# Whole-group stores, one-hot matrices built by comparison, and a first edge layer in halves

### What is the reference?

```python
# layer 0: messages from dst to src (and the other way)
feat_out = h @ W_out + b_out
a_out = segment_sum(feat_out[dst] * ow[:, None], src, num_segments=N)
# layer 1: weights of each edge from its 16 attributes
r = silu(edge_rbf @ M1)
r = silu(r @ M2)
r = silu(r @ M3)
tpw = (r @ M4).reshape(-1, 4, C)
```

### What was edited?

The one-hot matrices are no longer transposed. The destinations of all edges are written once, as numbers, to a row in HBM; two DMAs per quad bring 256 of them each into all 128 partitions, and VectorE compares them there with the bucket's base plus the partition's number, which gives the transposed one-hot matrix at once. The transposes on TensorE and the copies of their results on ScalarE go. The MLP's result is stored by one DMA per group of 8 columns, not by four of two columns. The first layer's four products take 64 rows of contraction each, in the two halves of the array and in two PSUM banks, in place of 128 rows. The small operations on records go from seven to four per quad, and source and inner weight are kept side by side in one table. VectorE prepares a quad after moving the MLP's results out, not before.

```diff
@@ -430,6 +431,7 @@
         self.layer, self.acted = s.sems("mlp_layer", 3), s.sems("mlp_acted", 3)
         self.rows_loaded, self.stored = s.sems("mlp_rows_loaded", 2), s.sems("mlp_stored", self.OUT)
         self.low, self.high = K.ps[4], K.ps[5]
+        self.first = K.psum[:, 0:2, 0:2 * P].rearrange("p b (j t) -> p b j t", t=P)
         self.weight_part = K.psum[:, 6:8, 0:DIM]
...
@@ -442,15 +444,16 @@
 
     def pe_attr(self, pe, g, k):
         pe.wait_ge(self.attr_ready, g + 1)
-        if not (isinstance(g, int) and g == 0):
-            pe.wait_ge(self.acted[0], g)
         self.nc.tensor.transpose(self.low[:, 0:EP], self.attr[:, k % 2, :],
                                  self.K.ident[0:EP, 0:EP]).then_inc(self.turned, 1)
 
     def pe_layer1(self, pe, g):
         pe.wait_ge(self.attrT_ready, g + 1)
-        for j in range(4):
-            ins = self.nc.tensor.matmul(self.low[:, j * P:j * P + EP], self.m1[:, j, :], self.attrT, start=True, stop=True)
+        for j in range(2):
+            for half in range(2):
+                rows = slice(half * C, half * C + C)
+                ins = self.nc.tensor.matmul(self.first[:, half, j, 0:EP], self.m1[rows, 2 * half + j, :],
+                                            self.attrT[rows, :], start=True, stop=True)
         ins.then_inc(self.layer[0], 1)
 
...
-    def act_store(self, act, g, k, p):
-        act.wait_ge(self.evacuated, g * 4 + p + 1)
+    def act_store(self, act, g, k):
+        act.wait_ge(self.evacuated, g * 4 + 4)
         act.wait_ge(self.noted, g + 1)
-        act.dma_start(self.table[:, bass.ds(g * self.GROUP + 2 * p, 2), :],
-                      self.out[k % self.OUT][:, 2 * p:2 * p + 2, :]).then_inc(self.stored[k % self.OUT], 16)
+        act.dma_start(self.table[:, bass.ds(g * self.GROUP, self.GROUP), :],
+                      self.out[k % self.OUT]).then_inc(self.stored[k % self.OUT], 16)
 
...
-        self.nc.scalar.activation(self.hid[0].rearrange("p (j t) -> p j t", t=EP),
-                                  self.low.rearrange("p (j t) -> p j t", t=P)[:, :, 0:EP],
+        self.nc.scalar.activation(self.hid[0].rearrange("p (b j t) -> p b j t", b=2, t=EP), self.first[:, :, :, 0:EP],
                                   ACT.Silu).then_inc(self.acted[0], 1)
...
@@ -736,14 +741,15 @@
 
         out_row = take(RING, QUAD, WROW)
         rec = take(RECS, QUAD, REC)
-        which = take(2, QUAD, P)
+        dst_wide = take(WIDE, 2, PAIR)
         whichT = take(2, QUAD * P)
-        src_all, local_all, iw_all = take(CHUNKS), take(CHUNKS), take(CHUNKS)
-        valid, shift = take(RECS, QUAD), take(RECS, QUAD)
+        ids, local_all = take(CHUNKS, 2), take(CHUNKS)
+        shift = take(RECS, QUAD)
         place_i = take(RECS, QUAD).bitcast(I32)
 
         zero = s.sb("zero", [P, 2 * WROW])
...
@@ -813,7 +821,12 @@
                     if not first:
                         sp.wait_ge(spread_out, (n - RECS + 1) * QUAD)
                         hold(sp)
+                    if not (first and h < WIDE):
+                        sp.wait_ge(matched, n - WIDE + 1)
+                        hold(sp)
                     for p, off in enumerate(offsets(nc, sp, K, n * QUAD)):
+                        sp.dma_start(dst_wide[:, h % WIDE, p, :], lanes_bc(dst_row[bass.ds(off, PAIR)])).then_inc(
+                            wide_loaded[h % WIDE], 16)
                         sp.dma_start(rec[:, h, 2 * p:2 * p + 2, :],
                                      records[bass.ds(off, PAIR), :].rearrange("(p c) w -> p c w", c=2)).then_inc(rec_loaded[h], 16)
...
@@ -877,6 +891,7 @@
             order = Chain(dve, step, link.n)
             order(TS(W.key_i, src_i, 7, None, ALU.arith_shift_right))
             order(nc.vector.tensor_copy(W.key, W.key_i))
...
@@ -908,40 +924,39 @@
                 r = h % RECS
                 n = i * QUADS + h
                 here = bass.ds(i * SLOTS + QUAD * h, QUAD)
+                dve.wait_ge(wide_loaded[h % WIDE], LOAD * (QUADS // WIDE) * i + LOAD * (h // WIDE + 1))
+                if not (isinstance(i, int) and i == 0 and h < 2):
+                    dve.wait_ge(spread, n * 2 - 2)
+                TT(whichT[:, h % 2, :].rearrange("p (a m e) -> p a m e", m=2, e=P), dst_wide[:, h % WIDE, :, :].rearrange(
+                    "p a (e m) -> p a m e", m=2), bc(K.base[:, here].rearrange("p (a m) -> p a m", m=2).unsqueeze(3), [P, 2, 2, P]),
+                   ALU.is_equal).then_inc(matched, 1)
                 dve.wait_ge(rec_loaded[r], LOAD * (QUADS // RECS) * i + LOAD * (h // RECS + 1))
                 if not (isinstance(i, int) and i == 0 and h < RECS):
                     dve.wait_ge(sent[h % RING], SENT * (QUADS // RING) * i + SENT * (h // RING - 1))
-                TT(local_all[:, here], rec[:, r, :, R_DST], K.base[:, here], ALU.subtract).then_inc(localised, 1)
-                nc.vector.tensor_copy(src_all.bitcast(I32)[:, here], rec[:, r, :, R_SRC].bitcast(I32))
-                nc.vector.tensor_copy(iw_all[:, here], rec[:, r, :, R_IW])
-                TT(shift[:, r, :], rec[:, r, :, R_PLACE], K.dump[:, (h * QUAD) % DUMPS:(h * QUAD) % DUMPS + QUAD],
-                   ALU.subtract).then_inc(stepped, 1)
+                nc.vector.scalar_tensor_tensor(local_all[:, here], rec[:, r, :, R_DST], K.lane[:, :], K.base[:, here],
+                                               ALU.add, ALU.subtract).then_inc(localised, 1)
+                nc.vector.tensor_copy(ids[:, here, :].bitcast(I32), rec[:, r, :, R_SRC:R_IW + 1].bitcast(I32))
                 dve.wait_ge(localised, n + 1)
-                TT(which[:, h % 2, :, :], bc(K.count[:, 0:P].unsqueeze(1), [P, QUAD, P]),
-                   bc(local_all[:, here].unsqueeze(2), [P, QUAD, P]), ALU.is_equal).then_inc(matched, 1)
-                TS(valid[:, r, :], local_all[:, here], float(P), None, ALU.is_lt).then_inc(stepped, 1)
-                dve.wait_ge(stepped, n * 3 + 2)
-                TT(shift[:, r, :], shift[:, r, :], valid[:, r, :], ALU.mult).then_inc(stepped, 1)
-                dve.wait_ge(stepped, n * 3 + 3)
-                TT(place_i[:, r, :], shift[:, r, :], K.dump[:, (h * QUAD) % DUMPS:(h * QUAD) % DUMPS + QUAD],
-                   ALU.add).then_inc(prepared, 1)
+                nc.vector.scalar_tensor_tensor(shift[:, r, :], local_all[:, here], float(P),
+                                               K.dump[:, (h * QUAD) % DUMPS:(h * QUAD) % DUMPS + QUAD],
+                                               ALU.is_ge, ALU.mult).then_inc(stepped, 1)
+                dve.wait_ge(stepped, n + 1)
+                TT(place_i[:, r, :], shift[:, r, :], rec[:, r, :, R_PLACE], ALU.max).then_inc(prepared, 1)
 
             def ahead(i, h, n):
                 return (i, h + n) if h + n < QUADS else (i + 1, h + n - QUADS)
 
             def turn(i):
                 for h in range(QUADS):
-                    j, q = ahead(i, h, 2)
-                    if not isinstance(j, int) or j < LAPS_X:
-                        if not (isinstance(j, int) and j == 0 and q < 2):
-                            dve.wait_ge(turned, j * QUADS + q - 1)
-                        prepare(j, q)
                     k = h // 2
                     if more(i, k, 0):
                         for p in (0, 1) if h % 2 == 0 else (2, 3):
                             mlp.dve_evacuate(dve, i, k, p)
                         if h % 2 and more(i, k, 4):
                             mlp.dve_attr(dve, i, k + 4)
+                    j, q = ahead(i, h, 2)
+                    if not isinstance(j, int) or j < LAPS_X:
+                        prepare(j, q)
 
...
@@ -974,6 +989,9 @@
                                  scale=1.0 / NODES).then_inc(col_sd, 1)
             act.wait_ge(h_ready, 1)
             act.dma_start(tiles_of(h), y[:, :, :]).then_inc(h_written, 16)
+            act.wait_ge(dst_ready, 1)
+            act.dma_start(dst_row[0:EDGES].rearrange("(p c) -> p c", p=EP), W.spare).then_inc(dst_written, 16)
+            act.dma_start(dst_row[EDGES:EDGES + PAIR].rearrange("(p c) -> p c", p=1), far_row[:, :]).then_inc(dst_written, 16)
             for t in range(TILES):
...
 
-            def turn_out(i, h):
-                act.wait_ge(turned, i * QUADS + h + 1)
-                nc.scalar.activation(whichT[:, h % 2, :], K.ps[h % 2][:, :], ACT.Copy).then_inc(turned_out, 1)
-
             def spread_of(i, h, p):
                 n = i * QUADS + h
                 if p == 0:
+                    act.wait_ge(prepared, n + 1)
                     if not (isinstance(i, int) and i == 0 and h < RING):
                         act.wait_ge(sent[h % RING], SENT * (QUADS // RING) * i + SENT * (h // RING))
                     nc.scalar.activation(out_row[:, h % RING, :, DIM], rec[:, h % RECS, :, R_LOCAL], ACT.Copy)
@@ -1007,11 +1022,6 @@
             def turn(i):
                 for h in range(QUADS):
                     k, g = h // 2, i * 8 + h // 2
-                    n = (h + 1) % QUADS
```

(96 more changed lines are left out.)

### Where does the old version spend its time?

How to read it: one execution, slowest core, us unless ns; L and a number is a source line. 1 busy time by engine, 2 the same in 40 slices (tenths; PEclk the granted TensorE clock), 3 DMA queues, 4 the chain that set the end, 5 groups by cost and what they waited for, 6 DMA issues and landing times. The chain is left out here.

```text
span 11011.5 us, 146402 instructions
## 1 busy us (share of the span) xinstructions
PE 7624.7 (69%) x30911; PEld 5356.4 (49%) x30912; DVE 6111.9 (56%) x15409; ACT 3016.7 (27%) x9318; POOL 5128.1 (47%) x5011
## 2 busy tenths in 40 slices
PE   0254888888878677777777669986777777763294
PEld 0122555555545365555665336664555555553163
DVE  2795444444434366666665233335888888876313
ACT  0001444444444300000000122222555555541021
POOL 0001555555555577777776000004777777770000
PEclk9566999999999899999999879988999999997597
DMA  5112555555555556666667320015666655663312
GB/s 201 48 40 86 165 172 168 168 170 166 171 159 165 158 197 203 205 203 202 201 204 180 133 85 27 27 39 176 192 191 191 193 189 184 189 171 95 105 34 83
DMA packets 843878, 1635.06 MB, mean 148 GB/s; under 512 B 230310, under 2 KB 426264, under 8 KB 816432
## 3 DMA queue, kind: packets, MB, share of 16 engines
q0 software_dynamic: 241296, 667.87, 20.7%
q1 hardware_dynamic: 457949, 700.83, 19.1%
q10 hardware_dynamic: 144448, 264.61, 6.9%
HBM read 1057.41 MB, written 604.22 MB: 151 GB/s over the span
## 5 line engine op out<-in xcount | busy, mean ns | idle before, releaser
L1727 POOL DMA_INDIRECT msg_got<-up,msg_index x1664 | 1826.5, 1098 | 2034.8 <-DVE msg_index L1739 1539.9
L841 POOL DMA_INDIRECT sent_rows<-exp_second_half x1664 | 1625.2, 977 | 2185.8 <-ACT exp_second_half L1004 1769.1
L1238 POOL DMA_INDIRECT pair_got<-feat_in,pair_index x1664 | 1666.6, 1002 | 554.8 <-issue 451.0
L1825 PE MATMUL psum<-msg_first,msg_same 128*128 128x256 f32 x3328 | 1102.5, 415 | 714.1 <-DVE msg_second L1764 687.7
L1806 ACT ACTIVATE msg_xsh<-msg_got,msg_row 128x64 f32<-128x64 f32 x4992 | 1237.0, 334 | 1153.2 <-DMA msg_got<-up,msg_index 1108.8
L544 DVE TENSOR_TENSOR exp_first_half<-psum,exp_second_half 125x512 f32<-125x512 f32 x800 | 553.3, 692 | 1553.9 <-PE psum L468 1550.5
L1111 PE MATMUL psum<-exp_fo,exp_second_half 128*128 x3328 | 973.3, 419 | 463.0 <-ACT exp_second_half L1004 412.0
L1314 PE MATMUL psum<-pair_got,pair_pick_in 128*128 128x256 f32 x3328 | 893.6, 415 | 561.2 <-DMA pair_got<-feat_in,pair_index 560.6
L1825 PEld LDWEIGHTS psum<-msg_first,msg_same 128*128 128x128 f32 x3328 | 641.9, 203 | 961.6 <-DVE msg_acc L1771 811.0
L1825 PE MATMUL psum<-msg_second,msg_same 128*128 128x256 f32 x3328 | 1056.1, 401 | 0.0
L1314 PEld LDWEIGHTS psum<-pair_got,pair_pick_in 128*128 128x128 f32 x3328 | 652.2, 204 | 774.8 <-DMA pair_got<-feat_in,pair_index 688.0
(11 more groups left out here) (377 smaller groups left out, 11166.6 us busy)
## 6 DMA issues: line engine op xcount, KB each, us to landing
pair_sent<-sent_rows SPq DMA_DIRECT2D x208, 1056.0 KB, 5.3
msg_row<-edge_w SPq DMA_DIRECT2D x832, 264.0 KB, 3.1
edge_w<-exp_first_half ACTq DMA_DIRECT2D x800, 257.8 KB
sent_rows<-exp_zero SPq DMA_DIRECT2D x101, 264.0 KB, 4.8
sent_rows<-exp_second_half POOLq DMA_INDIRECT x1664
pair_got<-feat_in,pair_index POOLq DMA_INDIRECT x1664, 2.8
msg_got<-up,msg_index POOLq DMA_INDIRECT x1664, 3.2
rows_dst<-in_edge_rows SPq DMA_DIRECT2D x4, 4687.5 KB, 56.8
```

The source lines that it names most:

```text
L841: nc.gpsimd.indirect_dma_start(out=sent_rows[:, :], out_offset=bass.IndirectOffsetOnAxis(ap=place_i[:, h % RECS, c:c + 1], axis=0), in_=ou ...
L1238: nc.gpsimd.indirect_dma_start(out=got[:, QUAD * h + c, :], out_offset=None, in_=feat_in[:, :], in_offset=bass.IndirectOffsetOnAxis(ap=ind ...
L1727: nc.gpsimd.indirect_dma_start(out=got[:, QUAD * h + c, :], out_offset=None, in_=table[:, :], in_offset=bass.IndirectOffsetOnAxis(ap=index ...
L1825: ins = nc.tensor.matmul(K.ps[(2 * h + p) % 8][:, 0:DIM], same[:, h % 2, c, :], terms.rearrange("p k d -> p (k d)"), start=(n == 0 and k = ...
```

### How fast was the old version?

| | |
|---|---|
| time, median of 3 | 10979.72 us (10978.47 to 11013.86) |
| profiled execution, its own time | 11013.07 us |
| its span | 11011.5 us |
| mean granted TensorE clock | 0.88 of full speed |
| PE busy | 7624.7 us (69%) |
| DVE busy | 6111.9 us (56%) |
| POOL busy | 5128.1 us (47%) |
| ACT busy | 3016.7 us (27%) |
| DMA | 1635.06 MB, mean 148 GB/s |

### What happened to the run time?

Slower: a run takes 2.6% more time than it did.

The changed kernel takes 11270.82 us (median of 4, 11254.48 to 11287.38) against 10979.09 us (median of 4): a ratio of 1.026, 95% interval 1.0232 to 1.0289, so it is slower by 2.6%. The profiled execution took 11262.03 us, its span is 11260.4 us, 248.9 us longer than before.

The account below looks back on a forecast made before the run. The prediction took ScalarE's blocked stores of edge_w to hold the expand loop: 6.4 us per quad, 0.3 less, times 416 saves 125 us, later stages unchanged, giving 10,860 us, range 10,450 to 11,150.

Parts of the forecast that it names:

- The step that failed: Expand loop: longer runs and unblocked ScalarE stores outweigh the added destination reads, giving 6.4 us per quad, 125 us in all.
- the forecast gain of 0.3: Expand loop: a quad takes 6.4 us, 0.3 less, which times 416 quads gives 125 us.
- Back-pressure of the stores: Stores of edge_w on ScalarE's queue: each waits for the bytes ahead, four occupying 10.26 of 13.4 us per two quads.
- a fixed price per DMA: Stores of edge_w: price per DMA, not per byte; a quarter of them gives 5.5 us per quad, 10,480 us; one in four.
- The removed work: Expand loop: transposes and copies taken away, 0.65 and 0.59 us per quad.
- the ceiling that the prediction gave to GpSimd: Expand loop: GpSimd's scatters need 4.9 us per quad, limiting the gain to 1.8 us per quad, 750 us.
- The way to slower: Expand loop: the stage goes by bytes, added reads crowd the stores, a quad takes 7.1 us: 11,145 us; slower had chance 0.30.

### Why was the prediction wrong?

The prediction was 10,860 us (10,450 to 11,150), a gain of 125 us; measured were 11,271 us, a loss of 292 us, 2.6%.

**The main cause.** The changed kernel brings the destinations into all partitions by two more DMAs of 128 packets per quad, on the same DMA engines as the edge stores. Without these loads, and with all else changed (the one-hot matrices are left out of its result), the kernel took 10,810 us; with them 11,271 us: the loads cost about 460 us, 4.3%. They cost this because the stores have 125 partitions and so run on five of the 16 DMA engines: ScalarE's DMAs left 130 packets each, 125 rows and five closing packets of 4 bytes, one per engine used, where a load of 128 partitions left 144, 128 and 16. With the same whole-group stores cut at partition 112, which spreads them over more engines, the changed kernel took 10,380 us with every load in place, 8% less.

**Where the mechanism lay.** The loads were paid for by packets, not by bytes. Cut from 1024 to 64 bytes per partition, with as many packets, they left the time at 11,246 us. A store packet of a whole group has 8448 bytes and takes 345 ns, one of two columns 2112 bytes and 97 ns. Suppose that an engine takes one packet of each queue in turn. The four loads of a quad then need 36 turns on each engine, up to 36 times 345 ns = 12.4 us while a store is in flight, where a quad lasts 7.6 us; before it was 18 turns of 97 ns, 1.7 us. That is an estimate from above, since a quad brings only 12.5 packets of the edge stores to an engine.

The packet records (not a view of the profile) show the turns. With no packet of ScalarE's queue in flight, some 177 load packets start per us. There are 347 us in the stretch from 2000 to 3000 us in which ScalarE's queue is at work (nine packets or more start in the us) and no load runs freely on the other eleven engines (fewer than 30 load packets start): there about 12 load packets start per us beside 13 of ScalarE's, and 81% of the load packets are followed by one of ScalarE's within a few ns of their end, where any other moment finds one in 10% of the cases. With the loads cut to 64 bytes it is 12 beside 13, and 85%.

The rest follows in the trace. VectorE stands 364 of 1000 us for loads (none before), a load's issue takes up to 4.99 us in place of 0.33, and the loop falls into phases: stores run while the engines of the core stand, then the core works while for 16.5% of the time no store is in flight (1.0% before). How far ahead SyncE may load (dst_row has buffers for four quads) was not varied, and may have a part in these phases.

The Trainium skill, "DMA: Bandwidth & Descriptors", section "Queues, rings and completion order", says that a DMA engine goes round the queues that have work, a packet at a time, and the records agree. It gives a typical packet some 9 to 17 descriptors. The records differ: each one of a load or a store is a single row, and it is single rows that take turns.

**The step that failed** is "longer runs and stores that ScalarE no longer waits for should win a little more than that costs", where "that" is the added loads. The first half was right: with the whole-group store alone the kernel took 10,779 us, a gain of 1.9%, 0.47 us per quad (6.73 to 6.26), and ScalarE's stand ahead of a quad with nothing shown that it waits for went from 230.5 us per 1000 to 1.9 (7.1 in the changed kernel). The second half was mis-sized: the loads cost 1.3 us per quad (6.30 without them, 7.62 with them), and the forecast gain of 0.3 became a loss of 0.9. Their cost was set by bytes, 262 KB beside 1130, with a mean DMA share of 54% that looked like room; that mean hid five engines at 107% and eleven at about 30%, and on the five it was the packets that counted.

**Back-pressure of the stores.** That a store is held by the traffic ahead of it was right. Its rival, a fixed price per DMA, had one chance in four: the kernel before, with each store cut in two and so twice as many DMAs, took 10,350 us, 5.7% less, and issuing its stores took ScalarE 262 us per 1000 in place of 525. That it is the bytes ahead was not shown. With the whole-group store alone the five engines were as full (106%), with the same bytes per quad in a quarter of the packets, and none of its 80 issues took more than 0.28 us, which speaks for packets.

**The removed work.** 0.65 us of transposes and 0.59 us of copies per quad were given no gain by themselves, and that was right: without the added loads the changed kernel takes 10,810 us, no better than the 10,779 us of the store alone. Even with the stores spread it is worth nothing: 10,380 us with the whole change, 10,350 us without. Both then come near the ceiling that the prediction gave to GpSimd, 4.9 us per quad: they run at 5.2 and 5.1 us, with the scatters and the gaps between them filling 97% of the time. Without the change TensorE is nearly full there as well (995 of 1000 us, with it 902), so the removed transposes might count beside a faster GpSimd, which was not tried.

**The way to slower** was named as added reads that crowd the stores by their bytes, 7.1 us per quad and 11,145 us. The side was right and the size too small, since with long store packets it was not the bytes. With stores of two columns in the changed kernel (11,169 us, 7.2 us per quad) it comes close: there the loads came in time, the five engines were full (110%) and ScalarE was blocked by its stores instead. That fits a cost by work, but no run varied the loads' bytes beside short stores.

### What carries over to other kernels?

A mean share over all DMA engines can hide a few that are full: divide a queue's packets by its DMAs, and where the closing packets are fewer than 16, scale that queue's share up to the engines that it uses. Try cutting a transfer of 125 partitions into 112 and 13: here this alone gave 5.7%, for a loop of two rounds and the semaphore counts doubled. Before small loads are put beside long stores on the same engines, count packets as well as bytes; and work that is taken off engines which wait for something else gives nothing back.

### What was not expected of the hardware?

- The price of a load was one of packets: a sixteenth of the bytes moved the ratio only from 1.026 to 1.0224.
- Fewer and longer store packets gave 1.9% without the loads, and with the loads they cost: 11,271 us against 11,169 us with short ones.
- Which engine's queue is held up while it issues a DMA depends on the length of the store packets: with short store packets ScalarE's issue was blocked (4.90 us for one store), with long ones SyncE's (4.99 us for one load of 8 KB).
- The mean granted TensorE clock followed how steadily TensorE was fed: 0.92 in the loop before, 0.83 after, where it stood 8 to 9 us at a time, 1.00 (2.4 GHz) with the stores of the kernel before spread. In the changed kernel one of the products that give the edges their rows took 436 ns on average against 418 ns before. That the stops cause the lower clock, and this then adds to them, is a reading that no run separates.
